# Single-row DMAs on SyncE for six tiles of an edge sort and six tiles of a layer's gathers

## The edit

GpSimd leaves out tiles 42 to 47 of the sort and tiles 386 to 391 of layer 2's gathers. SyncE moves their rows instead: for each of the 128 partitions it reads six row numbers from SBUF into registers and issues six DMAs of one row each, the address taken from the register. In the sort it begins when the payload has landed; in layer 2 it does 4 or 5 partitions after the loads of each lot. All who waited for the sort or for the last lot also wait for these DMAs.

```diff
--- before.py
+++ after.py
@@ -59,6 +59,11 @@
 
 LOT_QUADS = (4, 3)
 LOTS = 2 * PIECES
+
+
+SP_TILES = 6
+SP_SORTS = range(3 * LOT, 3 * LOT + SP_TILES)
+SP_GATHERS = range(TILES - SP_TILES, TILES)
 
 COMBOS = [(0, 0, 0), (0, 1, 1), (1, 0, 1), (1, 1, 0), (1, 1, 1), (2, 1, 1)]
 
@@ -258,7 +263,7 @@
 
         names = ["dst_in", "consts_in", "payload_in", "x_in", "hot_ready", "hist_ready", "cm_ready", "chist_ready",
                  "spread_ready", "counted", "incl_ready", "base_ready", "mix_step", "bin_step", "iota_ready",
-                 "hot_tile", "cum_ready", "extracted", "row_step", "rows_ready", "sorted", "begin_step",
+                 "hot_tile", "cum_ready", "extracted", "row_step", "rows_ready", "sorted", "sorted_sp", "gathered_sp", "begin_step",
                  "diag_ready", "first_ready", "first_read", "sort_done", "meta_first", "meta_in", "meta_step",
                  "hT_ready", "hT_copied", "y_ready", "y_used", "msg_ready",
                  "x1_stored", "out_stored", "mix_ready", "consts_step", "numbers", "staged", "related"]
@@ -329,8 +334,22 @@
                 sp.dma_start(windows(k * X_WINS, n), by_window(x)[:, k * X_WINS:k * X_WINS + n, :])\
                     .then_inc(s["x_in"], 16)
 
-
-            sp.wait_ge(s["sorted"], 16 * TILES)
+            def row_of(table_of, p, tiles, most):
+                return nc.values_load_multi_w_load_instructions(
+                    table_of[p:p + 1, tiles[0]:tiles[0] + SP_TILES], engines=[ENG.SP], min_val=0, max_val=most,
+                    skip_runtime_bounds_check_because=SAFE)[1]
+
+            sp.wait_ge(s["rows_ready"], SP_SORTS[-1] // LOT + 1)
+            sp.wait_ge(s["payload_in"], 16 * X_PIECES)
+            for p in range(P):
+                to = row_of(rows_i, p, SP_SORTS, SLOTS - 1)
+                for j, t in enumerate(SP_SORTS):
+                    sp.dma_start(rows_out[ds(to[j], 1), :], pay[p:p + 1, t * ROW:(t + 1) * ROW])\
+                        .then_inc(s["sorted_sp"], 16)
+
+
+            sp.wait_ge(s["sorted"], 16 * (TILES - SP_TILES))
+            sp.wait_ge(s["sorted_sp"], 16 * P * SP_TILES)
             sp.wait_ge(s["sort_done"], 1)
             for slot in range(2):
                 sp.wait_ge(h_stored[slot], 16 * h_pieces)
@@ -370,6 +389,10 @@
                              by_window(x1)[:, n * GROUP:(n + 1) * GROUP, :]).then_inc(dx_in[n % 2], 16)
                 if n >= 2:
                     load_feat(n)
+                for p in range(P * n // LOTS, P * (n + 1) // LOTS):
+                    come = row_of(src_c, p, SP_GATHERS, NODES - 1)
+                    for j, t in enumerate(SP_GATHERS):
+                        sp.dma_start(recs[p:p + 1, t, 0:FEAT], x1[ds(come[j], 1), :]).then_inc(s["gathered_sp"], 16)
 
             store(2, out, s["out_stored"])
             sp.wait_ge(s["out_stored"], 16 * len(STORE_ENDS))
@@ -382,10 +405,12 @@
                     pool.wait_ge(s["rows_ready"], t // LOT + 1)
                 if t % PIECE == 0:
                     pool.wait_ge(s["payload_in"], 16 * (t // PIECE + 1))
-                pool.indirect_dma_start(rows_out, bass.IndirectOffsetOnAxis(rows_i[:, t:t + 1], 0),
-                                        pay[:, t * ROW:(t + 1) * ROW], None).then_inc(s["sorted"], 16)
-
-            pool.wait_ge(s["sorted"], 16 * TILES)
+                if t not in SP_SORTS:
+                    pool.indirect_dma_start(rows_out, bass.IndirectOffsetOnAxis(rows_i[:, t:t + 1], 0),
+                                            pay[:, t * ROW:(t + 1) * ROW], None).then_inc(s["sorted"], 16)
+
+            pool.wait_ge(s["sorted"], 16 * (TILES - SP_TILES))
+            pool.wait_ge(s["sorted_sp"], 16 * P * SP_TILES)
             for slot in range(2):
                 pool.wait_ge(h_stored[slot], 16 * h_pieces)
             for t in range(TILES):
@@ -421,7 +446,7 @@
             for n in range(LOTS):
                 t0, nt = lot_tiles(n)
                 wait(pool, gathered[2][n % 2], 16 * nt * (n // 2))
-                for t in range(t0, t0 + nt):
+                for t in range(t0, min(t0 + nt, SP_GATHERS[0])):
                     pool.indirect_dma_start(recs[:, t, 0:FEAT], None, x1,
                                             bass.IndirectOffsetOnAxis(src_c[:, t:t + 1], 0))\
                         .then_inc(gathered[2][n % 2], 16)
@@ -838,7 +863,11 @@
 
             def edge_sum(n):
                 t0, nt = lot_tiles(n)
-                dve.wait_ge(gathered[2][n % 2], 16 * nt * (n // 2 + 1))
+                if n < LOTS - 1:
+                    dve.wait_ge(gathered[2][n % 2], 16 * nt * (n // 2 + 1))
+                else:
+                    dve.wait_ge(gathered[2][n % 2], 16 * (nt * (n // 2 + 1) - SP_TILES))
+                    dve.wait_ge(s["gathered_sp"], 16 * P * SP_TILES)
                 nc.vector.tensor_reduce(e_sum[:, 0:nt], rows(t0, nt), axis=AX.X, op=ALU.add).then_inc(e["summed"], 1)
 
             def edge_centre(n):
```

## What the kernel has to compute

```python
h = jnp.maximum(_layernorm(x, axis=-1), 0.0)                  # x: 100000 x 32
x = x + _L0_gnn_ref(h, edge_index, edge_weight1, edge_attr_3, edge_attr_5, L0_gnn_W)
h = jnp.maximum(_layernorm(x, axis=-1), 0.0)
x = x + _L1_gnn_ref(h, edge_attr_32, L1_gnn_eps, src, dst)

# layer 1, for each of 50000 edges: gather, contract with the coefficients, sum by target
src = node_irreps[edge_index[0]]
feats = {0: src[:, :M][:, :, None], 1: src[:, M:].reshape(E, M, 3)}
for idx, (le, ln, lo) in enumerate(COMBOS):
    base = jnp.einsum('ijk,ei,emj->emk', CG[le, ln, lo], sh[le], feats[ln])
    msg[lo] = msg[lo] + jnp.einsum('io,eik->eok', W[idx], base)
agg0 = jax.ops.segment_sum(msg[0].reshape(E, M), tgt, num_segments=N)
agg1 = jax.ops.segment_sum(msg[1].reshape(E, 3 * M), tgt, num_segments=N)

# layer 2
m = jax.nn.relu(node_feat[src] + edge_feat)
neigh = jax.ops.segment_sum(m, dst, num_segments=node_feat.shape[0])
return (1.0 + eps[0]) * node_feat + neigh
```

## The kernel as it stood

| what | value |
|---|---|
| median of 3 runs | 1770.75 us |
| range | 1766.24 to 1782.34 us |
| profiled execution, its own time | 1789.79 us |
| span of the profile | 1787.9 us |
| GpSimd (POOL) busy | 1251.0 us, 70% |
| VectorE (DVE) busy | 1330.7 us, 74% |
| ScalarE (ACT) busy | 854.1 us, 48% |
| TensorE (PE) busy | 903.4 us, 51% |
| chain of waits, lines L402, L385, L425 of POOL | 21%, 21%, 13% |
| chain of waits, "issue" | 26% |

### Profiler output for the unedited kernel

One profiled execution on the slowest core, in us unless ns is written; L12 is line 12 of the kernel. 1 busy time (PEld: TensorE's weight loads), 2 busy tenths in 40 slices (PEclk: granted clock), 3 DMA queues, 4 the chain that ended last, 5 costly groups with the idle time before them and its releaser, 6 DMA issues.

```text
span 1787.9 us, 22020 instructions
## 1 busy us (share of the span) xinstructions
PE 903.4 (51%) x4470; PEld 611.4 (34%) x4470; DVE 1330.7 (74%) x3573; ACT 854.1 (48%) x3824; POOL 1251.0 (70%) x1278
## 2 busy tenths in 40 slices
PE   4566666661000666665667666622434333433477
PEld 2223333320000344443444445511333333333366
DVE  7899999991000888888888888936877786778788
ACT  1001001010000777767776774305787877787863
POOL 0777777777776777777777774557777777777456
PEclk9999999999999976657665758975555555555579
DMA  8921121211002111211112001542222222222027
GB/s 261 270 73 48 52 53 48 56 50 28 17 16 26 18 17 18 21 17 17 18 20 28 14 14 42 153 122 55 51 55 48 55 56 49 49 55 59 15 73 217
DMA packets 268774, 105.18 MB, mean 59 GB/s; under 512 B 121824, under 2 KB 266848, under 8 KB 268640
## 3 DMA queue, kind: packets, MB, share of 16 engines
q1 hardware_dynamic: 205472, 69.38, 16.2%
q0 software_dynamic: 37632, 21.55, 6.8%
q10 hardware_dynamic: 25536, 12.85, 2.6%
HBM read 56.53 MB, written 47.17 MB: 58 GB/s over the span
## 4 chain that ended last, share of the span: by engine, by line
POOL 55%; issue 26%; DVE 8%; DMA 4%; PE 3%; ACT 2%; DVEq 1%; SPq 0%; ACTq 0%; POOLq 0%
POOL h_rows L402 21%; POOL sorted_rows L385 21%; POOL recs L425 13%; DMA pay<-in_payload 3%; PE acc L1033 3%; DVE rel L800 2%; DVE table L727 2%; ACT spots L466 1%; DVE table L818 1%; DVE table L906 1%; DVE oh L810 1%; DVE oh L719 0%; DVE y L898 0%; DVE y L842 0%; DVE y L884 0%
## 5 line engine op out<-in xcount | busy, mean ns | idle before, releaser
L466 ACT ACTIVATE spots<-recs 128x32 f32<-128x32 f32 x3136 | 680.6, 307 | 143.6 <-DVE recs L767 141.9
L1033 PE MATMUL acc<-spots,oh 128*128 128x128 f32 x2352 | 497.5, 378 | 381.6 <-issue 280.3
L1033 PEld LDWEIGHTS acc<-spots,oh 128*128 128x128 f32 x2352 | 429.4, 274 | 485.2 <-issue 430.2
L385 POOL DMA_INDIRECT sorted_rows<-pay,rows_i x392 | 396.5, 1011 | 167.9 <-issue 128.2
L402 POOL DMA_INDIRECT h_rows<-h,meta_i x392 | 381.3, 973 | 123.6 <-issue 119.2
L425 POOL DMA_INDIRECT recs<-x,src_c x392 | 370.0, 944 | 135.3 <-issue 124.2
L727 DVE TENSOR_TENSOR table<-table,acc 128x128 f32 x784 | 218.2, 278 | 77.1 <-PE acc L1033 64.8
L760 DVE TENSOR_TENSOR prod<-y,meta_i 128x576 f32<-128x576 f32 x196 | 147.6, 753 | 97.0 <-PE y L1050 96.2
L1042 PE MATMUL hT_ps<-ident,h_rows 128*128 128x128 f32 x98 | 40.6, 414 | 349.2 <-DMA h_rows<-h,meta_i 348.2
L1003 PE MATMUL acc<-hot,k 128*128 128x208 f16 x390 | 138.8, 356 | 118.4 <-DVE hot L575 117.5
L580 DVE SCALAR_TENSOR_TENSOR junk<-k,bin_f,acc 128x208 f16<-128x208 f16 x392 | 164.0, 418 | 20.1 <-PE acc L1008 17.8
(11 more groups left out here) (86 smaller groups left out, 1102.1 us busy)
## 6 DMA issues: line engine op xcount, KB each, us to landing
h<-d_cen ACTq DMA_DIRECT2D x28, 448.0 KB, 3.0
dx<-x SPq DMA_DIRECT2D x28, 448.0 KB, 3.8
table<-in_x SPq DMA_DIRECT2D x13, 896.0 KB, 6.3
x<-table SPq DMA_DIRECT2D x6, 1792.0 KB, 7.8
out<-table SPq DMA_DIRECT2D x6, 1792.0 KB, 8.1
pay<-in_payload SPq DMA_DIRECT2D x14, 602.0 KB
sorted_rows<-pay,rows_i POOLq DMA_INDIRECT x392
h_rows<-h,meta_i POOLq DMA_INDIRECT x392, 2.4
```

Source lines behind the costliest of these rows:

```text
L385: pool.indirect_dma_start(rows_out, bass.IndirectOffsetOnAxis(rows_i[:, t:t + 1], 0), pay[:, t * ROW:(t + 1) * ROW], None).then_inc(s["sor ...
L466: last = nc.scalar.activation(spots[:, q % TURNS, j, c, :], recs[:, t, 0:FEAT], ACT.Copy, scale=recs[:, t, FEAT + 1 + c:FEAT + 2 + c])
L1033: last = nc.tensor.matmul(acc[q % TURNS][:, j, :], oh[:, q % TURNS, j, :], spots[:, q % TURNS, j, :, :].rearrange("p c f -> p (c f)"), sta ...
```

## On the chip

Run time went up by 8.0%.

The changed kernel takes 1911.55 us (median; 1907.42 to 1936.86), against 1776.55 us for the kernel before on the same chips: a ratio of 1.0797, 95% interval 1.071 to 1.0884. It is slower by 135 us, and outside the predicted range. Ratios and intervals go by the fast executions of each kernel alone, and the profiled execution after (1936.86 us) is a slow one, so it is read here stage by stage. In the profile's numbers the execution after (span 1935.1 us) is 147 us longer than the one before (1787.9 us).

A forecast was written before the change was run, and what follows sets the result against it. The prediction took GpSimd's indirect writes to bound the sort and SyncE to be just in time in both stages: 1770.75 less 8 us saved in the sort gives 1763 us, range 1755 to 1845.

The forecast's parts named there:

- GpSimd bounds the sort, and six tiles fewer free it by 8 us: Sort: GpSimd issues indirect writes back to back until 564 us and layer 1 waits; six fewer at 1.3 us save 8 us.
- The gathers of layer 2 give 0 to 1 us: Layer 2's last lot: VectorE and ScalarE set the pace by then, so an earlier last gather gains 0 to 1 us.
- 0.61 us a row is the threshold in both stages: SyncE, sort and layer 2: 469 us for 768 rows, and GpSimd's 17.5 us a lot, each allow 0.61 us a row.
- A row costs 0.47 to 0.68 us, likeliest 0.56 to 0.60: SyncE's row DMAs: plain issue 0.47 us, plus at most 0.21 us for reading the register and forming the address.
- Part of the register work hides behind the issue: SyncE's row DMAs: register work partly overlaps the DMA issue, making a row 0.56 to 0.60 us.
- The range up to 1845 us: Whole kernel: range 1755 to 1845 us, with every 0.01 us a row above 0.61 costing up to 15 us.
- The way to the other side, 0.66 us a row and 1839 us: Both stages: sort ends 28 us later, layer 2 adds some 40 us; slower by over 1% had chance 0.43.
- Layer 2 pays by late dx loads: Layer 2 at 0.66 us a row: SyncE needs 532 us instead of 490, dx loads come late, adding some 40 us.

## Looking back

### Why the prediction was wrong

The main cause: SyncE reads six row numbers into registers for each of 128 partitions, from an address that is no multiple of 16 bytes, and such a read takes 1.57 us. In the sort 24 of these reads are longer still, up to 2.8 us, for a reason that stays open. With the reads and six row DMAs of 0.41 us and more a partition takes 4.30 us, a row 0.72 us (0.68 to 0.70 us in layer 2), where in either stage 0.61 us would have let SyncE keep up with GpSimd. With nothing else changed than the read, eight words from a multiple of 16 bytes (0.80 us) of which six are used, the change takes 1774.84 us instead of 1911.55, at a ratio of 0.9953 (0.9898 to 1.0008) to the kernel before.

- **GpSimd bounds the sort, and six tiles fewer free it by 8 us.** Right. Its last write starts at 556.3 instead of 563.9 us, and with the short reads, where SyncE is in time, layer 1 begins 9.0 us earlier.
- **The gathers of layer 2 give 0 to 1 us.** Right in that nothing is to be won there. With the short reads, where no dx load comes late, layer 2 even takes 2.6 us more up to its last pass, 529.5 us against 527.0, and VectorE's waits for GpSimd's gathered rows add up to 41.6 us against 39.2. What delays those rows was not tried.
- **0.61 us a row is the threshold in both stages.** Right as far as the runs bracket it. For six rows it is 3.66 us a partition. With five tiles instead of six a partition takes SyncE 3.63 us in the sort, its rows end at 556.3 us, level with GpSimd, and layer 1 begins 7.9 us earlier than before; with six and 4.30 us a partition it begins 77.6 us later. Layer 2 takes 527.1 us with three tiles, 531.4 with five and 594.2 with six (before 527.0), so most of the loss comes with the sixth, but some microseconds are paid below the threshold.
- **A row costs 0.47 to 0.68 us, likeliest 0.56 to 0.60.** This is the step that failed and that the forecast's miss comes from. It took SyncE's plain issues, 0.47 us apart, as the DMA's part, and bounded the register part by ScalarE's 0.83 us for four reads and four instructions, 0.21 us each. The first was too high: a row DMA with its address costs 0.41 us back to back, and 0.43 us in the mean. The second was carried from one kind of read to another. ScalarE's reads of four values begin at multiples of 16 bytes and take 0.31 us in all; on the same queue a read of six values from an address that is none took 1.65 us, five times as long for one and a half times the values. In the change such a read takes 1.57 us as a rule and 1.73 us in the mean of the sort, 1.73 / 6 = 0.29 us a row, and the row is 0.29 + 0.43 = 0.72 us, above the range's upper bound.
- **Part of the register work hides behind the issue.** No row was given for this, and it does not: in the queue the read from 613.83 us runs for 1.58 us, and the address of the next DMA is formed only behind it, at 615.44 us.
- **The range up to 1845 us.** By the prediction's own sum a row at its upper bound of 0.68 us already gives 1763 + 7 x 15 = 1868 us, so the range did not cover the cost band that it was built on. With 0.72 us the same sum gives 1763 + 11 x 15 = 1928 us, as an estimate; 1911.55 us were measured.
- **The way to the other side, 0.66 us a row and 1839 us.** This was the mechanism that came about, sized too small: 28 us were expected in the sort and 40 in layer 2, and 77.6 and 67.2 came. What it had as the less likely case was thus the right mechanism with too cheap a row. Above the threshold each 0.01 us a row costs 7.7 us in the sort: (0.72 - 0.61) x 768 = 84 us, less the 8 us by which GpSimd's end has moved. The two losses are independent: with the sort's part of the change alone the kernel took 1853.16 us, with layer 2's part alone 1843.54 us.
- **Layer 2 pays by late dx loads.** Half right. VectorE waits 42.5 us for dx, spread over 14 lots, because the loads stand behind row DMAs in one queue, and then, which the prediction did not have, 24.2 us in the last lot for the rows themselves.

The Trainium skill, page "Runtime: NRT & Kernel Launch", section "Instruction fetch mechanics", gives about 200 ns a register, even in bulk, for loads of registers from HBM. The reads here are from SBUF; those that do not begin at a multiple of 16 bytes come near that figure (0.2 us for each word more), and the others do not: eight aligned registers took 0.76 us, where 200 ns each would be 1.6 us. Worked out from the page's figure, as an estimate, six registers are 1.2 us, and a partition 1.2 + 6 x 0.41 = 3.7 us, right at the threshold of 3.66; 4.30 us were measured.

The row DMAs themselves are not the cause: with the registers read once and the rows sent to a spare tensor, 768 of them took 335 us, and the kernel 1777.40 us.

### What to carry to other kernels

Before work moves to an idle queue, price its unit on that queue and compare with the pace of the engine it runs beside: here it cost 0 to 4 us a stage up to the threshold, and above it the whole excess was paid, in each stage. Being free is not yet a gain: with the short reads the change came out level with the kernel before. Price a register read by its own row in the trace, for its address and its count, and not by one of another shape; let it begin at a multiple of 16 bytes and take whole groups of four words, even if some are thrown away. And when a queue also carries loads that others wait for, small DMAs ahead of them delay these first.

### What the runs showed of the hardware

A register read on SyncE costs 0.52 us for four words from a multiple of 16 bytes and 0.24 us for the next four; from another address it costs 0.49 us for one word and about 0.2 us for each more, even if a group of four aligned words lies inside. Reads of partition 0 and of partitions 3 to 18 take the same. ScalarE's and VectorE's reads of four aligned words take 0.31 and 0.34 us, and ScalarE's read of six from another address 1.65 us; only SyncE was measured in all kinds. These are medians: in the sort 24 of the change's 128 reads took 1.8 to 2.8 us instead of 1.57.

The window pass that ends each layer has two lengths, 64 to 65 us and 87 to 89 us, and two executions come between (79 us). Both are found without the change: two executions of the same program took 1789.79 us with passes of 89.0 and 63.6 us, and 1766.62 us with 65.3 and 64.4 us. With both passes long or both short, a single time has a scatter of some 47 us that says nothing of a change. In the long form VectorE's subtraction of four elements often takes 1.04 us where 0.15 us is its length elsewhere in the trace:

```profile
1886.41 1.05 POOL L437 TENSOR_TENSOR spots<-stage 128x512 f32<-128x512 f32 x1 [1.11 <-ACT stage L505]
1886.44 1.04 DVE L825 TENSOR_TENSOR rel<-stage,begin_part 128x4 f32<-128x4 f32 x1
```

Here it starts 0.03 us after a GpSimd multiply and ends with it; in this pass 47 of the 49 subtractions end with such a multiply. The 49 add up to 34.4 us in this long pass and to 9.2 us in the short one of the same execution, about the difference between the passes (87.5 and 65.4 us). The Trainium skill, page "SBUF — State Buffer", section "SBUF: two separate sides", says that VectorE with two inputs in SBUF and a GpSimd operation that reads SBUF exclude each other for the whole instruction. The rows agree: GpSimd's multiply and the subtraction both read stage in SBUF, and the one that starts second runs until the first is done. What lets an execution fall into the long or the short form was not tried.
